# GpSimd's stores of x1 and z and its reload of x, issued by SyncE in one place per pair, with two z buffers

## The diff under test

GpSimd issues no transfer in the graph layers any more. SyncE loads xbuf for the first pair behind the small parameters. For the pairs 0 to 2 it stores x1 and z of both lanes and reloads both xbufs in one place, `retire(p)`, which stands behind layer 1 of the pair after; for this SyncE's program of a pair is cut into `head` (ahead of and through layer 1) and `rest` (layers 2 to 4). z_nat becomes two buffers of 4 KB per partition, one for each lane, since its stores now go out later than the normalisation of the other lane. GpSimd keeps the normalisation and the sums and no longer waits for stores.

```diff
--- before.py
+++ after.py
@@ -140,7 +140,7 @@
             nat_lo = [sb(f"nat_lo{n}", [P, KB, D], F32R) for n in range(2)]
             agg_hi = [sb(f"agg_hi{h}", [P, HW], F32R) for h in range(2)]
             agg_lo = [sb(f"agg_lo{h}", [P, HW], F32R) for h in range(2)]
-            z_nat = sb("z_nat", [P, KB, D])
+            z_nat = [sb(f"z_nat{n}", [P, KB, D]) for n in range(2)]
             z_fold = sb("z_fold", [P, HK, D])
             cand = [sb(f"cand{h}", [P, HW]) for h in range(2)]
             gate_z = [sb(f"gate_z{h}", [P, HW]) for h in range(2)]
@@ -338,7 +338,17 @@
                         sp.wait_ge(z_mm, slots_done)
                         sp.dma_start(exact(w_cur[lane][:]), wc_dram[layer]).then_inc(w_cur_loaded[lane], 16)
 
-                    def pair(p, last):
+                    def layer(p, l, last):
+                        if not last:
+                            chunk(p, l, 0)
+                            chunk(p, l, 1)
+                        weights(1, l, S_PAIR * p + SLOTS * l)
+                        if not last:
+                            chunk(p, l, 2)
+                            chunk(p, l, 3)
+                        weights(0, l + 1, S_PAIR * p + SLOTS * l + 2)
+
+                    def head(p, last):
                         if not last:
                             for lane in range(2):
                                 sp.wait_ge(hT_ready[lane], 2 * LAYERS * p + 2)
@@ -346,15 +356,26 @@
                                 sp.wait_ge(nat_ready, S_PAIR * p + 2 + 2 * lane)
                                 sp.dma_start(xn[lane][:], batch(x, 2 * p + 2 + lane)).then_inc(xn_loaded[lane], 16)
                         weights(0, 1, S_PAIR * p + 2)
-                        with sp.Fori(1, LAST) as l:
-                            if not last:
-                                chunk(p, l, 0)
-                                chunk(p, l, 1)
-                            weights(1, l, S_PAIR * p + SLOTS * l)
-                            if not last:
-                                chunk(p, l, 2)
-                                chunk(p, l, 3)
-                            weights(0, l + 1, S_PAIR * p + SLOTS * l + 2)
+                        layer(p, 1, last)
+
+                    def retire(p):
+
+                        for lane in range(2):
+                            b = 2 * p + lane
+                            sp.wait_ge(x1_done, 2 * b + 2)
+                            detach(sp)
+                            sp.dma_start(batch(x1_dram, b), xbuf[lane][:]).then_inc(x1z_stored, 16)
+                            sp.wait_ge(ln2_done, b + 1)
+                            detach(sp)
+                            sp.dma_start(batch(z_dram, b), z_nat[lane][:]).then_inc(x1z_stored, 16)
+                        sp.wait_ge(x1z_stored, 64 * p + 64)
+                        detach(sp)
+                        for lane in range(2):
+                            sp.dma_start(xbuf[lane][:], batch(x, 2 * p + 2 + lane)).then_inc(xbuf_loaded[lane], 16)
+
+                    def rest(p, last):
+                        with sp.Fori(2, LAST) as l:
+                            layer(p, l, last)
                         if not last:
                             chunk(p, LAST, 0)
                             chunk(p, LAST, 1)
@@ -372,10 +393,18 @@
                                      (gb_row[:, 0, :], gamma.rearrange("(o d) -> o d", o=1)),
                                      (gb_row[:, 1, :], beta.rearrange("(o d) -> o d", o=1))):
                         sp.dma_start(dst, src).then_inc(params_loaded, 16)
+                    for lane in range(2):
+                        sp.dma_start(xbuf[lane][:], batch(x, lane)).then_inc(xbuf_loaded[lane], 16)
                     sp.wait_ge(wc_stored, 16 * LAYERS)
-                    with sp.Fori(0, PAIRS - 1) as p:
-                        pair(p, False)
-                    pair(PAIRS - 1, True)
+                    head(0, False)
+                    with sp.Fori(0, PAIRS - 2) as p:
+                        rest(p, False)
+                        head(p + 1, False)
+                        retire(p)
+                    rest(PAIRS - 2, False)
+                    head(PAIRS - 1, True)
+                    retire(PAIRS - 2)
+                    rest(PAIRS - 1, True)
                     for lane in range(2):
                         sp.wait_ge(x1_done, 4 * (PAIRS - 1) + 2 * lane + 2)
                         sp.dma_start(batch(x1_dram, B - 2 + lane), xbuf[lane][:]).then_inc(x_last_stored, 16)
@@ -387,25 +416,15 @@
 
                         b = 2 * p + lane
                         pool.wait_ge(x1_done, 2 * b + 2)
-                        detach(pool)
-                        pool.dma_start(batch(x1_dram, b), xbuf[lane][:]).then_inc(x1z_stored, 16)
-                        norm_apply(pool, KB, xbuf[lane], z_nat, mv2[lane], rstd, stats_done, number + 1,
+                        norm_apply(pool, KB, xbuf[lane], z_nat[lane], mv2[lane], rstd, stats_done, number + 1,
                                    norm_step, 2 * number + 1, ln2_done)
                         pool.wait_ge(ln2_done, b + 1)
-                        detach(pool)
-                        pool.dma_start(batch(z_dram, b), z_nat[:]).then_inc(x1z_stored, 16)
-                        nc.gpsimd.tensor_tensor(z_fold[:], z_nat[:, 0:HK, :], z_nat[:, HK:KB, :], ALU.add).then_inc(fold_step, 1)
+                        nc.gpsimd.tensor_tensor(z_fold[:], z_nat[lane][:, 0:HK, :], z_nat[lane][:, HK:KB, :], ALU.add).then_inc(fold_step, 1)
                         pool.wait_ge(fold_step, 3 * b + 1)
                         nc.gpsimd.tensor_tensor(z_fold[:, 0:2, :], z_fold[:, 0:2, :], z_fold[:, 2:4, :], ALU.add).then_inc(fold_step, 1)
                         pool.wait_ge(fold_step, 3 * b + 2)
                         nc.gpsimd.tensor_tensor(zsum[:, b, :], z_fold[:, 0, :], z_fold[:, 1, :], ALU.add).then_inc(fold_step, 1)
-                        pool.wait_ge(x1z_stored, 32 * b + 32)
                         pool.wait_ge(fold_step, 3 * b + 3)
-                        pool.dma_start(xbuf[lane][:], batch(x, b + 2)).then_inc(xbuf_loaded[lane], 16)
-
-                    pool.wait_ge(first_loaded[(CHUNKS - 1) % 6], 16 * ((CHUNKS - 1) // 6 + 1))
-                    for lane in range(2):
-                        pool.dma_start(xbuf[lane][:], batch(x, lane)).then_inc(xbuf_loaded[lane], 16)
 
                     with pool.Fori(0, PAIRS - 1) as p:
                         for lane in range(2):
```

## The computation

```python
def gnn(x, adj, mask, weight, w_ih, w_hh, b_ih, b_hh):
    A = (adj != 0)
    h = x
    for l in range(5):
        m = einsum('bnd,de->bne', h, weight[l])
        agg = einsum('bij,bid->bjd', A, m)
        h = gru_cell(agg, h, w_ih, w_hh, b_ih, b_hh)   # sigmoid, sigmoid, tanh
    return h * mask[..., None]

def ffn(x, ...):
    # one routing per graph from mean(x, axis=1) @ Wr + br; top 2 of 8 experts
    # out = sum of the two experts' gelu(x @ W1 + b1) @ W2 + b2, by weight
    return layer_norm(out + x, gamma, beta)

x = x + gnn(layernorm(x), adj, nodemask, ...)      # this sum is x1
x = x + ffn(layernorm(x), ...)                     # this layernorm is z
```

## Baseline

| | us |
|---|---|
| median of 3 runs | 863.59 (863.22 to 865.7) |
| the profiled execution, its own time | 865.1 |
| span of the profiled execution | 862.3 |
| TensorE (PE) busy | 801.4 (93%) |
| VectorE (DVE) busy | 662.1 (77%) |
| ScalarE (ACT) busy | 467.6 (54%) |
| GpSimd (POOL) busy | 290.1 (34%) |

### Profiler output for the unedited kernel

The page is one execution under the profiler, slowest core; times in us unless marked ns, Lnnn a source line. Parts: engine busy times, 40 slices in busy tenths (PEclk is TensorE's granted clock), DMA queues, the critical chain, the costliest instruction groups (busy, mean ns, idle before and its releaser), DMA issues. The chain is left out here.

```text
span 862.3 us, 12669 instructions
## 1 busy us (share of the span) xinstructions
PE 801.4 (93%) x3711; PEld 652.4 (76%) x3711; DVE 662.1 (77%) x1392; ACT 467.6 (54%) x722; POOL 290.1 (34%) x293
## 2 busy tenths in 40 slices
PE   4899999999999999999999999999999978787883
PEld 2688888888878888887888888888888866665662
DVE  5778767778987767888776778866666666899897
ACT  2444444487344445863444468544444327988872
POOL 5217000006880000078600001840000033788886
PEclk9999999999999999999999999999999968999997
DMA  9922222222622223125222231221001028565433
GB/s 307 332 93 74 79 91 84 93 92 68 207 67 91 78 98 115 50 84 182 91 71 105 91 102 50 91 68 37 18 18 36 1 73 230 144 180 143 122 88 95
DMA packets 73376, 89.29 MB, mean 104 GB/s; under 512 B 4405, under 2 KB 57095, under 8 KB 73351
## 3 DMA queue, kind: packets, MB, share of 16 engines
q1 hardware_dynamic: 68870, 76.51, 27.9%
q0 software_dynamic: 2880, 10.49, 4.1%
q10 hardware_dynamic: 1600, 2.00, 0.6%
HBM read 74.44 MB, written 14.55 MB: 103 GB/s over the span
## 5 line engine op out<-in xcount | busy, mean ns | idle before, releaser
L454 PE MATMUL ps_agg<-a_mat,nat_hi 128*128 128x512 f32 x640 | 252.3, 394 | 0.4 <-DVE nat_lo L729 0.4
L454 PE MATMUL ps_agg<-a_mat,nat_lo 128*128 128x512 f32 x640 | 250.2, 391 | 0.0
L454 PEld LDWEIGHTS ps_agg<-a_mat,nat_hi 128*128 128x128 f32 x640 | 120.9, 189 | 26.6 <-DVE nat_lo L729 1.2
L454 PEld LDWEIGHTS ps_agg<-a_mat,nat_lo 128*128 128x128 f32 x640 | 120.9, 189 | 25.2
L635 ACT ACTIVATE hT_hi<-hT 128x512 fp32r<-128x512 f32 x64 | 40.5, 633 | 140.2 <-DVE hT L760 140.2
L718 DVE SCALAR_TENSOR_TENSOR cand<-ps_hn,bias_hh,cand 128x512 f32<-128x512 f32 x80 | 59.9, 749 | 72.6 <-ACT cand L604 72.0
L391 POOL DMA_DIRECT2D x_dram<-xbuf x6 | 5.7, 944 | 315.0 <-DVE xbuf L684 315.0
L604 ACT ACTIVATE cand<-ps_r,bias_rz 128x512 f32<-128x512 f32 x80 | 55.1, 688 | 80.3 <-PE ps_r L472 79.4
L620 ACT ACTIVATE cand<-cand,bias_ih 128x512 f32<-128x512 f32 x80 | 58.0, 725 | 57.9 <-DVE cand L721 57.9
L768 DVE TENSOR_TENSOR hT_lo<-hT,hT_hi 128x512 fp32r<-128x512 f32 x64 | 48.2, 753 | 43.8 <-ACT hT_hi L635 43.8
L472 PE MATMUL ps_z<-hT_hi,w_hhT 128*128 128x512 f32 x160 | 69.6, 435 | 0.0
(11 more groups left out here) (204 smaller groups left out, 1755.1 us busy)
## 6 DMA issues: line engine op xcount, KB each, us to landing
a_raw<-in_adj_dram SPq DMA_DIRECT2D x52, 512.0 KB, 3.4
w_cur<-wc_dram SPq DMA_DIRECT2D x38, 384.0 KB, 3.7
a_next<-in_adj_dram SPq DMA_DIRECT2D x12, 512.0 KB, 7.0
xn<-in_x_dram SPq DMA_DIRECT2D x8, 512.0 KB, 4.4
xbuf<-in_x_dram POOLq DMA_DIRECT2D x8, 512.0 KB, 4.5
z_in<-z_dram SPq DMA_DIRECT2D x8, 512.0 KB, 4.3
w_raw<-in_L_ffn_W_dram SPq DMA_DIRECT2D x32, 128.0 KB, 2.3
z_res<-z_dram SPq DMA_DIRECT2D x8, 512.0 KB, 4.7
```

The lines of the kernel that those rows point to most:

```text
L454: mm = nc.tensor.matmul(ps_agg[h][:], part[lane][:, k, :], a_mat[lane][:, k, half(h)], start=(k == 0 and part is nat_hi), stop=(k == KB - ...
```

## Timing with the edit

The edit hardly moved the run time (-0.18%).

| | before | after |
|---|---|---|
| median of 22 runs, us | 863.97 (863.22 to 865.7) | 862.48 (861.85 to 863.81) |
| span of the profiled execution, us | 862.3 | 860.9 |

The ratio is 0.9982, 95% interval 0.9976 to 0.9989: the changed kernel is faster by 1.5 us, 0.18%.

A forecast was written before the change was run, and what follows sets the result against it. The prediction took TensorE's matmuls to bound the time where the change acts; with GpSimd's relief, SyncE's burst and the start at 0 and the handover at -0.5, 863.6 - 0.5 gave about 863.1 us, range 861.0 to 866.0.

The forecast's parts named there:

- TensorE's matmuls bound the time where the change acts: Middle pair, 200 to 355 us: TensorE busy 153.50 of 155 us, never waiting for a transfer or GpSimd; matmuls unchanged.
- The waits for hT: Graph layers: TensorE waits 5.1 us for the new hT; these waits end on VectorE, whose order stays.
- GpSimd is an engine that nothing waits for: Graph layers: the change removes GpSimd's issue time and waits for landings; price on the path 0.
- The burst on SyncE: SyncE's queue after w_cur (251.46): next chunk leaves near 262.5, lands near 269, compared at 274.44; cost 0.
- The slower outcome of 873 us: Burst slower than 313 GB/s, chunk after its compare, VectorE then TensorE stand 3 to 4 us in three pairs; slower 0.12.
- The start: Kernel start: loads of x move behind the last chunk on the same queue; estimate 0, give or take 0.5 us.
- 0.5 us off at the end of a block: Handover at a block's end: may shorten because GpSimd issues no transfer; 0.5 us taken off.

## Afterwards

### Why the time was predicted right and its main term wrong

**The main cause.** The changed kernel is faster by 1.5 us (ratio 0.9982, 0.9976 to 0.9989) because GpSimd's sum of z, an operation with two inputs in SBUF, runs 2.4 us earlier and so holds VectorE for a shorter time. Before, it kept a 0.69 us operation of VectorE (hT_lo) for 2.62 us in each of two pairs of graphs (1 and 2 of the pairs 0 to 3); after, it keeps another one (hT) for 1.70 us. TensorE stands behind that state, so each pair became shorter by 0.9 to 1.0 us and the graph layers by 1.9. With nothing but the sum put ahead of the z store's issue in lane 1, and all transfers still on GpSimd, the hold fell to 1.08 - 0.69 = 0.39 us and the ratio was 0.9965 (0.9951 to 0.9979). With the sums left out, the kernel before and the changed one take the same time from pair to pair within 0.1 us (165.5 and 165.6 us): no gain or loss from issuing the transfers on SyncE shows by itself.

**TensorE's matmuls bound the time where the change acts, and the change leaves them alone.** Right as far as it goes: TensorE is busy for 801.4 and 801.5 us. But in a middle pair (200 to 355 us) it stood still for 1.50 us before and 0.56 after, and that is what moved the time. The waits for hT were taken as given, since VectorE's order stays; two of them fell from 1.3 to 0.4 and 0.3 us, because the lengths of VectorE's operations changed and not their order.

**GpSimd is an engine that nothing waits for, so what is taken off it is worth 0.** This step failed. No wait by semaphore names GpSimd, but VectorE waited for it inside an instruction, where the table of waits shows nothing. It shows in durations. In the trace of the kernel before, hT_lo takes 691 ns at least, 693 in the median and 2618 at most:

```profile
L768 DVE TENSOR_TENSOR hT_lo<-hT,hT_hi x64: 691/693/2618, 44.2 to 668.2; 128x512 fp32r<-128x512 f32 x64
```

The maximum leads to two operations of 2.6 us, each with GpSimd's sum beside it on the timeline. The term was given 0 and was -1.9 us. The Trainium skill, "SBUF — State Buffer", section "Who interferes with whom", says that a VectorE instruction with two SBUF inputs contends with a GpSimd instruction that reads SBUF, because its second input comes through a read interface that both share. The traces agree: hT_lo and hT have two inputs in SBUF and were held 1.93 and 1.01 us, while agg_lo and the nat_lo that is read from PSUM, each with one input there, never took more than 0.70 us in either kernel.

**The burst on SyncE costs nothing.** Right. The four stores and two reloads went out between 251.05 and 262.1 us, the next chunk at 263.03 (forecast 262.5), its compare came at 273.53, and VectorE never waited for it. The slower outcome of 873 us needed that wait.

**The start costs 0, give or take 0.5 us.** Borne out: at the first hT_lo of pair 1 the two profiles are 0.02 us apart (210.34 and 210.36). One profile of each would not settle it, since over all seven kernels profiled, the two and five variants of them, this moment lies anywhere from 209.39 to 210.36 us. But it averages 209.89 us over the three kernels that load x first from GpSimd and 209.90 over the four that load it from SyncE.

**0.5 us off at the end of a block, since GpSimd issues no transfer.** Wrong: the handover to the feed-forward part is the same, with 4.17 us of idle time ahead of VectorE's reduction and 2.92 ahead of GpSimd's first work in both. This term was 0.

**The sum.** Forecast was -0.5 us from a term that is 0; measured was -1.5, from a term put at 0. The time (862.48 against a forecast of 863.1) lay in the range, and the change within the 0.3% that was held most likely, because both terms are small and have the same sign: as to the mechanism that was luck. The profiled executions also show 0.46 us lost at the end: the last four transposes take 1.12 instead of 0.66 us, since the granted clock fell to 1.2 GHz ahead of them. Over the seven kernels, one profiled execution each, they took 1.12 us in four, one of which has every transfer on GpSimd as before, and 0.66 to 0.74 us in three. That is too few to say whether it goes with the change, so what of the 0.4 us between -1.9 in the graph layers and -1.5 in the medians is due to it stays open.

### What to carry to other kernels

An engine that no semaphore waits for can still hold another: before a change to GpSimd's work is priced at 0, compare the longest and the median duration of VectorE's operations with two SBUF inputs, and look at what GpSimd ran beside each long one. What counts then is when GpSimd's SBUF-reading operations run, not how many transfers it issues; putting its two-input sum ahead of a store's issue was worth twice as much here (ratio 0.9965) as taking all transfers off it (0.9982). Put such an operation where VectorE reads PSUM, waits, or has time to spare: at the head of the last pair the changed kernel runs the three additions of the same sum (561.27 to 564.04 us) beside waits of VectorE and operations with an input in PSUM, and lengthens none of them.

### What the runs showed of the hardware

- A GpSimd operation queued behind a transfer's issue can hold VectorE before its own recorded start. Before the change, hT_lo started at 228.80, would have ended at 229.49, and the sum is recorded from 229.54; it took 2.62 us all the same, until 0.57 us behind the sum's end. Beside the same issue, with a short write in place of the sum behind it, hT_lo took 0.69 us.
- The hold lasts for one instruction and goes by turns. With the sum's first addition done twice in a row, VectorE's operation ended 0.55 us behind the first of them and not behind the second, and the second took 1.74 instead of 1.3 us. So GpSimd is held as well.
- A hold of VectorE costs time only where VectorE is late. At the head of pairs 1 and 2 a hold of 1.93 us made each pair 2.0 to 2.1 us longer than with no hold; at the head of pair 3 one of 0.35 us changed nothing (161.23 us to the end of the graph layers with it and without it).
- GpSimd's eight one-input operations of some 0.8 us each (the normalisation of z) lengthen VectorE's two-input ones by little: at most 0.83 us instead of 0.69.
